# One instruction for all experts in the gates, and a ninth buffer in the final sum, of a graph network with mixture-of-experts layer

### What does this kernel compute?

```
agg    = segment_sum(msg, dst) + b_gat                    # 4 heads x 4 experts per node
scores = layernorm(agg, gamma, beta).reshape(M, 4, 4).mean(1)
topk_s, topk_i = top_k(scores, 2)
w      = softmax(topk_s)
for ei in range(4):
    g   = where(topk_i == ei, w, 0).sum(-1)
    out = out + g * (gelu(x @ W1[ei] + b1[ei]) @ W2[ei] + b2[ei])
return x + out
```

### What was edited?

The score, rank and gate arrays of the four experts become one array each, so that one instruction works on all four experts: one reduction adds up the heads, one comparison of all with all (masked to the pairs above the diagonal by a constant, `upper`) takes the place of six, two reductions make the ranks, and the gates are three instructions. The division by the number of heads moves into ScalarE's exponential. Three buffers made from the keys become parts of one, `flags`; its first part is a ninth slot of the ring, so `FR` is 9, and the next part holds the last tile, which is loaded with the first nine pairs and weighed before quad 0. `EARLY_TILES` stays 16. The last tile's store moves to behind load 17.

```diff
+        upper = sb("upper", [P, EXP, EXP])
+        own_rank = sb("own_rank", [P, EXP])
-        edge_idx = sb("edge_idx", [P, GW * GG * NCH], I32)
-        starts = sb("starts", [P, TG + 1])
-        inside = sb("inside", [P, TG + 1])
+        IDX_W = GW * GG * NCH
+        flags = sb("flags", [P, IDX_W + 2 * (TG + 1)])
+        edge_idx = flags[:, 0:IDX_W].bitcast(I32)
+        starts = flags[:, IDX_W:IDX_W + TG + 1]
+        inside = flags[:, IDX_W + TG + 1:IDX_W + 2 * (TG + 1)]
...
-                    + [mid[:, :], late[:, 0:PAIR]])
+                    + [mid[:, :], late[:, 0:PAIR], flags[:, 0:PAIR]])
+        tail_slot = flags[:, PAIR:PAIR + EXP * D].rearrange("p (e c) -> p e c", e=EXP)
...
-        quad_steps = lambda quad: EARLY_TILES + 10 * (quad + 1) + (EXP if quad == QUADS - 1 else 0)
+        quad_steps = lambda quad: EARLY_TILES + EXP + 10 * (quad + 1)
...
-                sp.wait_ge(fin_step, 2 * (q + 1) if q < FR else quad_steps((q - FR) // 2))
+                sp.wait_ge(fin_step, 2 * (q + 1) if q < EARLY_PAIRS else quad_steps((q - EARLY_PAIRS) // 2))
...
             for q in range(FR):
                 load_final(q, q)
+            sp.dma_start(tail_slot[0:TAIL, :, :], y_d[(NB - 1) * P:N, :, :]).then_inc(tail_in, 16)
             for q in range(PAIRS):
                 store_final(q)
                 if q + FR < PAIRS:
                     load_final(q + FR, q % FR)
-                if q == PAIRS - FR:
-                    sp.dma_start(fin_slot[0][0:TAIL, 0, :, :], y_d[(NB - 1) * P:N, :, :]).then_inc(fin_in[0], 16)
-            sp.dma_start(out[(NB - 1) * P:N, :], nodes[0:TAIL, (NB - 1) * NX:(NB - 1) * NX + D]).then_inc(fin_out, 16)
+                if q == EARLY_PAIRS:
+                    sp.dma_start(out[(NB - 1) * P:N, :], nodes[0:TAIL, (NB - 1) * NX:(NB - 1) * NX + D]).then_inc(fin_out, 16)
...
-                nc.scalar.activation(nv[13][:, part], nv[12][:, part], ACT.Exp).then_inc(dexp_ready, 1)
+                nc.scalar.activation(nv[4][:, part], nv[3][:, part], ACT.Exp, scale=1.0 / HEADS).then_inc(dexp_ready, 1)
...
+            V.memset(upper[:, :, :], 0.0)
+            for e in range(EXP):
+                V.memset(own_rank[:, e:e + 1], float(EXP - 1 - e))
...
+            for e in range(EXP - 1):
+                last = V.memset(upper[:, e, e + 1:], 1.0)
+            done(last)
...
-                for e in range(EXP):
-                    last = V.tensor_reduce(points[e], n4(w[1])[:, :, :, e], axis=AX.X, op=ALU.add)
-                done(last)
-                for e in range(EXP):
-                    V.tensor_scalar(points[e], points[e], 1.0 / HEADS, None, ALU.mult)
-                    last = V.memset(places[e], float(EXP - 1 - e))
-                done(last)
-
-                for a in range(EXP):
-                    for b in range(a + 1, EXP):
-                        done(V.tensor_tensor(v[0], points[a], points[b], ALU.is_ge))
-                        V.tensor_tensor(places[b], places[b], v[0], ALU.add)
-                        done(V.tensor_tensor(places[a], places[a], v[0], ALU.subtract))
...
+                done(V.tensor_reduce(points, w[1].rearrange("p (n h e) -> p e n h", h=HEADS, e=EXP), axis=AX.X, op=ALU.add))
+                done(V.tensor_tensor(beats, points.unsqueeze(2).to_broadcast([P, EXP, EXP, count]),
+                                     points.unsqueeze(1).to_broadcast([P, EXP, EXP, count]), ALU.is_ge))
+                done(V.tensor_tensor(beats, beats, upper[:, :, :].unsqueeze(3).to_broadcast([P, EXP, EXP, count]), ALU.mult))
+                V.tensor_reduce(places, beats.rearrange("p a b n -> p b n a"), axis=AX.X, op=ALU.add)
+                V.tensor_reduce(pick, beats.rearrange("p a b n -> p a n b"), axis=AX.X, op=ALU.add)
+                done(V.tensor_reduce(v[0], points.rearrange("p e n -> p n e"), axis=AX.X, op=ALU.max))
+                done(V.tensor_tensor(places, places, pick, ALU.subtract))
+                done(V.tensor_tensor(places, places, own_rank[:, :].unsqueeze(2).to_broadcast([P, EXP, count]), ALU.add))
+                done(V.scalar_tensor_tensor(out=pick, in0=places, scalar=1.0, in1=points, op0=ALU.is_equal, op1=ALU.mult))
+                done(V.tensor_reduce(v[3], pick.rearrange("p e n -> p n e"), axis=AX.X, op=ALU.add))
+                V.tensor_tensor(v[3], v[3], v[0], ALU.subtract).then_inc(d_ready, 1)
...
-                for e in range(EXP):
-                    done(V.scalar_tensor_tensor(out=v[2], in0=places[e], scalar=0.0, in1=v[0], op0=ALU.is_equal, op1=ALU.mult))
-                    done(V.scalar_tensor_tensor(out=gate_of[:, e, :], in0=places[e], scalar=1.0, in1=v[1], op0=ALU.is_equal, op1=ALU.mult))
-                    done(V.tensor_tensor(gate_of[:, e, :], gate_of[:, e, :], v[2], ALU.add))
+                over_experts = lambda a: a.unsqueeze(1).to_broadcast([P, EXP, count])
+                V.scalar_tensor_tensor(out=pick, in0=places, scalar=0.0, in1=over_experts(v[0]), op0=ALU.is_equal, op1=ALU.mult)
+                done(V.scalar_tensor_tensor(out=gate_of, in0=places, scalar=1.0, in1=over_experts(v[1]), op0=ALU.is_equal, op1=ALU.mult))
+                done(V.tensor_tensor(gate_of, gate_of, pick, ALU.add))
...
+            dve.wait_ge(tail_in, 16)
+            for e in range(EXP):
+                if e:
+                    dve.wait_ge(fin_step, steps_taken[0])
+                weigh(NB - 1, e, TAIL)
             for quad in range(QUADS):
-                if quad == QUADS - 1:
-                    dve.wait_ge(fin_in[0], 16 * (PAIRS // FR + 1))
-                    for e in range(EXP):
-                        if e:
-                            dve.wait_ge(fin_step, steps_taken[0])
-                        weigh(NB - 1, e, TAIL)
```

More of the change, by code:

```diff
@@ L221, in gnn_ffn_kernel @@
         nw = [over(NB * FEAT) for _ in range(3)]
-        nv = [over(NB) for _ in range(14)]
-        score = [over(NB) for _ in range(EXP)]
-        rank = [over(NB) for _ in range(EXP)]
+        nv = [over(NB) for _ in range(5)]
+        score, rank, chosen = over(EXP, NB), over(EXP, NB), over(EXP, NB)
         den = over(NB, HEADS)
@@ L371, in gnn_ffn_kernel @@
         EARLY_TILES = NODE_PARTS[1]
-        assert PAIRS % FR == 0 and NB % 2 == 1 and EARLY_TILES == 2 * FR
+        EARLY_PAIRS = EARLY_TILES // 2
+        assert EARLY_TILES % 2 == 0 and NB % 2 == 1 and EARLY_PAIRS <= FR and (PAIRS - EARLY_PAIRS) % 2 == 0
+        tail_in = s("tail_in")
         fin_in = [s(f"fin_in{j}") for j in range(FR)]
         gates_ready, diag_ready, fin_mul = s("gates_ready"), s("diag_ready"), s("fin_mul")
-        QUADS = (PAIRS - FR) // 2
-        PE_TILES = list(range(EARLY_TILES)) + [EARLY_TILES + 2 * q + 1 for q in range(PAIRS - FR)]
+        QUADS = (PAIRS - EARLY_PAIRS) // 2
+        PE_TILES = list(range(EARLY_TILES)) + [EARLY_TILES + 2 * q + 1 for q in range(PAIRS - EARLY_PAIRS)]
         DIAGS = 4
@@ L1666, in gates @@
                 v = [a[:, part] for a in nv]
-                points, places = [a[:, part] for a in score], [a[:, part] for a in rank]
+                points, places, pick = score[:, :, part], rank[:, :, part], chosen[:, :, part]
+                beats = w[0].rearrange("p (a b n) -> p a b n", a=EXP, b=EXP)
                 n4 = lambda a: a.rearrange("p (n h e) -> p n h e", h=HEADS, e=EXP)
@@ L1715, in gates @@
[L1715 to L1721, removed]
@@ L1722, in gates @@
-                V.tensor_tensor(v[12], v[12], v[0], ALU.subtract).then_inc(d_ready, 1)
+                done(V.tensor_reduce(points, w[1].rearrange("p (n h e) -> p e n h", h=HEADS, e=EXP), axis=AX.X, op=ALU.add))
+                done(V.tensor_tensor(beats, points.unsqueeze(2).to_broadcast([P, EXP, EXP, count]),
+                                     points.unsqueeze(1).to_broadcast([P, EXP, EXP, count]), ALU.is_ge))
+                done(V.tensor_tensor(beats, beats, upper[:, :, :].unsqueeze(3).to_broadcast([P, EXP, EXP, count]), ALU.mult))
@@ L1723, in gates @@
+                done(V.scalar_tensor_tensor(out=pick, in0=places, scalar=1.0, in1=points, op0=ALU.is_equal, op1=ALU.mult))
+                done(V.tensor_reduce(v[3], pick.rearrange("p e n -> p n e"), axis=AX.X, op=ALU.add))
+                V.tensor_tensor(v[3], v[3], v[0], ALU.subtract).then_inc(d_ready, 1)
                 dve.wait_ge(dexp_ready, m + 1)
-                done(V.tensor_scalar_add(v[0], v[13], 1.0))
+                done(V.tensor_scalar_add(v[0], v[4], 1.0))
                 done(V.reciprocal(v[0], v[0]))
-                done(V.tensor_tensor(v[1], v[13], v[0], ALU.mult))
@@ L1727, in gates @@
-                for e in range(EXP):
-                    done(V.scalar_tensor_tensor(out=v[2], in0=places[e], scalar=0.0, in1=v[0], op0=ALU.is_equal, op1=ALU.mult))
-                    done(V.scalar_tensor_tensor(out=gate_of[:, e, :], in0=places[e], scalar=1.0, in1=v[1], op0=ALU.is_equal, op1=ALU.mult))
-                    done(V.tensor_tensor(gate_of[:, e, :], gate_of[:, e, :], v[2], ALU.add))
```

(7 more changed lines are left out.)

### What does the profiler show before the change?

One profiled execution on the slowest core, in us unless ns is written; L12 is line 12 of the kernel. 1 busy time (PEld: TensorE's weight loads), 2 busy tenths in 40 slices (PEclk: granted clock), 3 DMA queues, 4 the chain that ended last, 5 costly groups with the idle time before them and its releaser, 6 DMA issues.

```text
span 3728.8 us, 50331 instructions
## 1 busy us (share of the span) xinstructions
PE 2503.6 (67%) x8581; PEld 1545.5 (41%) x8581; DVE 2056.9 (55%) x5714; ACT 1425.6 (38%) x4241; POOL 2631.8 (71%) x2760
## 2 busy tenths in 40 slices
PE   3776667676676766766766668766657676657555
PEld 2444444444444444444444435433334343334334
DVE  8767778787767677777767653323232322222236
ACT  5257566654444444444444313222122222122223
POOL 3467667777777777777777767777777777777760
PEclk8878888889888888788888878988889898889878
DMA  4134333334444444444444442221112221112146
GB/s 158 47 105 115 107 105 108 109 107 116 116 115 116 116 115 116 115 116 116 116 115 116 125 122 73 50 46 44 40 40 45 44 46 40 44 35 50 40 135 236
DMA packets 183450, 346.82 MB, mean 93 GB/s; under 512 B 50076, under 2 KB 115813, under 8 KB 183248
## 3 DMA queue, kind: packets, MB, share of 16 engines
q0 software_dynamic: 111008, 238.19, 25.6%
q1 hardware_dynamic: 70976, 105.23, 7.9%
q10 hardware_dynamic: 1264, 1.11, 0.1%
HBM read 284.17 MB, written 60.17 MB: 92 GB/s over the span
## 4 chain that ended last, share of the span: by engine, by line
POOL 38%; DMA 23%; issue 18%; DVE 8%; PE 7%; SPq 4%; ACT 1%; DVEq 1%; POOLq 0%; ACTq 0%
POOL big L701 27%; DMA gathered<-h_d,big 22%; POOL gathered L686 10%; PE ps L1040 4%; SPq L534 4%; DVE big L1463 1%; PE ps L961 1%; DVE big L1152 1%; DVE big L1153 1%; ACT junk L762 1%; DMA weights<-y_d 1%; PE ps L1117 1%; PE ps L985 1%; DVE big L1192 1%; PE ps L983 1%
## 5 line engine op out<-in xcount | busy, mean ns | idle before, releaser
L686 POOL DMA_INDIRECT gathered<-h_d,big x1564 | 1484.1, 949 | 521.7 <-issue 285.7
L1040 PE MATMUL ps<-gathered,mid 128*128 x3512 | 1270.7, 498 | 537.0 <-SPq L531 324.2
L701 POOL DMA_INDIRECT big<-tab_d,big x1073 | 1019.1, 950 | 327.0 <-issue 327.0
L1040 PEld LDWEIGHTS ps<-gathered,mid 128*128 128x128 f32 x3512 | 723.9, 228 | 906.7 <-issue 777.0
L1078 PE MATMUL ps<-late,weights 128*128 128x512 f32 (+1 forms) x832 | 406.9, 640 | 391.3 <-ACT gathered L887 384.8
L1463 DVE TENSOR_TENSOR big<-big,ps 128x280 f32 x878 | 387.7, 442 | 406.6 <-PE ps L1040 391.7
L751 ACT ACTIVATE ps<-big 128x576 f32<-128x576 f32 (+3 forms) x342 | 222.2, 650 | 690.4 <-DVEq L1503 612.5
L1586 DVE COPY big<-edge_idx 128x30 int32 x33 | 6.9, 208 | 801.2 <-DMA big<-tab_d,big 801.2
L1440 DVE SCALAR_TENSOR_TENSOR mid<-ps,big,step_rows 128x256 f32<-128x256 f32 x878 | 415.0, 473 | 38.2 <-DVE big L1153 23.4
L1078 PEld LDWEIGHTS ps<-late,weights 128*128 128x128 f32 x832 | 165.5, 214 | 609.5 <-ACT gathered L887 415.2
L1087 PE MATMUL ps<-weights,gathered 128*128 128x256 f32 x1568 | 391.6, 393 | 39.1 <-ACT gathered L887 39.1
(11 more groups left out here) (303 smaller groups left out, 1953.7 us busy)
## 6 DMA issues: line engine op xcount, KB each, us to landing
gathered<-h_d,big POOLq DMA_INDIRECT x1564
y_d<-mid SPq DMA_DIRECT2D x48, 512.0 KB, 2.8
big<-tab_d,big POOLq DMA_INDIRECT x1073, 2.3
sums_d<-big SPq DMA_DIRECT2D x35, 360.0 KB, 2.3
weights<-y_d SPq DMA_DIRECT2D x12, 1024.0 KB, 9.7
h_d<-gathered SPq DMA_DIRECT2D x25, 280.0 KB, 2.2
xT_d<-gathered SPq DMA_DIRECT2D x25, 256.0 KB, 2.0
big<-in_x SPq DMA_DIRECT2D x3, 2048.0 KB, 10.3
```

Of the source, the lines that this page charges most:

```text
L686: nc.gpsimd.indirect_dma_start(gathered[:, n % RING, t, :], None, h_d[:, :], bass.IndirectOffsetOnAxis(ap=tile_cols[c][:, at:at + 1], axis ...
L701: nc.gpsimd.indirect_dma_start(edge_ring[:, g, q, :], None, tab_d[:, :], bass.IndirectOffsetOnAxis(ap=gat_slot[:, g, q:q + 1], axis=0)).th ...
L1040: last = nc.tensor.matmul(ps_step[k % PRING], onehot[:, k % RING, t, :], flat[:, bass.ds(slot + t * DX, DX)], start=(t == 0), stop=(t == W ...
```

### How long did it take before?

| | us |
|---|---|
| runs: lowest, median, highest of 3 | 3729.0, 3733.0, 3733.98 |
| the profiled execution's own time | 3730.54 |
| its span, first to last instruction | 3728.8 |
| busy: POOL, PE, DVE, PEld, ACT | 2631.8, 2503.6, 2056.9, 1545.5, 1425.6 |
| first call of `gates`, from its first instruction to the first diagonal | 3601.77 to 3621.31 |
| second call, the same | 3645.65 to 3670.85 |
| last quad of the final sum ends | 3722.62 |

### What happened to the run time?

The edit hardly moved the run time (-0.45%).

The changed kernel takes 3715.18 us (median of 5 runs, 3712.80 to 3717.35) beside 3731.98 for the kernel before (5 runs, 3729.0 to 3733.98): ratio 0.9955, interval 0.9941 to 0.9970, so 16.8 us less. In a repeat among the experiments it was 3713.22 beside 3734.13, ratio 0.9941 (0.9928 to 0.9955), 20.9 us less. The forecast was 3715, from a sum of 17.7.

The account below looks back on a forecast made before the run. GpSimd's gathers fill most of the span, untouched; the change acts behind the last one. Gates 5.1 plus final sum 12.6 make 17.7 us off the profiled 3730.54, giving 3712.8, or 3715 against the median; range 3707 to 3723.

Parts of the forecast that it names:

- Second call of `gates`: Second gates call, 33 tiles: 0.8 us saved in scores and ranks, 1.85 in the gate part, 2.7 in all.
- rival A: Gates and final sum cheaper than costed: unpenalised strides, early sums, evenly spread tail store; 22.8 us saved, 3710; chance 0.13.
- First call: First gates call, 16 tiles: 4.1 us saved, of which 2.4 arrive, as the second call awaits gathered sums.
- (1): Final sum: the tail leaves the end, so the last quad can start with pair 23; 9.5 us saved.
- (2): Final sum: one pair less in the last stage's queue; 3.2 us saved if the queue is the bound throughout.
- (3): Final sum: the tail's store moves behind load 17, ahead of loads 18 to 23; 1.9 us lost, bounds 0.3 and 3.8.
- rival B: Final sum: stores set the pace, the queue is not shorter, pair 23 lands where it did; 3718; chance 0.14.
- (4): Behind the last add: two stores remain instead of three; 1.8 us saved, between 0.4 and 2.4.
- The cover: Ahead of the final sum: the ninth load and tail's load, 10.2 us, fit into the DMA queue's idle time.
- rival D: Ahead of all quads: the tail's load lands late and VectorE waits; each microsecond past 3667 costs one; chance 0.02.
- C: Rival on both calls' strided reductions: wider strides cost more; 3718 in the mild case (0.09), slower than before (0.03).
- Any stretch ahead of 3590: Sign of failure, before the last stages: the prediction is wrong if any stretch ahead of 3590 moves.

Follow-up runs that it names:

- e6_inorder: Changed kernel with the score and both rank reductions reading in address order, summing other elements than the reference's; one run, 3719.3 us beside 3739.26 for the kernel before.
- e3_eight: Changed kernel without the ninth ring slot, the tail still weighed ahead of quad 0; 3717.99 us beside 3734.27 for the kernel before, ratio 0.9955.
- e4_store_end: Changed kernel with the tail's store back at the very end; 3715.54 us beside 3734.27 for the kernel before, ratio 0.9948.
- e7_adds: Changed kernel with the adds of tiles 12 to 15 moved into the second call of gates; 3719.67 us beside 3739.26 for the kernel before, ratio 0.9946.

### Why it came out as forecast, and where it did not

From the first gather to the end the change saved 17.7 us in its first profile and 20.0 in the repeat; the sum was 17.7. That the sum is met in the first is partly luck, as errors in four parts cancel: 1.83 us for 2.4 from the first call, 2.92 for 2.7 from the second, 10.11 for 10.8 up to the last add, and 2.85 for 1.8 behind it.

- **Second call of `gates`**: forecast 2.7 saved, measured 25.20 - 22.28 = 2.92. The strided price was the right choice: 1.03 to 1.08 us where 1.06 was put down, and rival A's 0.71 is what `e6_inorder` shows without stride. Score and gate parts came to 6.53 and 0.93 for 6.8 and 0.95.
- **First call**: it is 4.35 us shorter (4.1 forecast, 4.7 at most), and as forecast not all arrives. Seen from the first gather, the second call starts 1.83 us earlier (2.4 forecast), and it starts by a wait for the gathered sums of 0.97 us, which land 5.50 us after the last gather (5.3). So the mechanism is the one that was named, the landing, and 2.5 of the 4.35 us do not arrive. The wait of 0.97 us is only a part of them, because VectorE itself comes to the second call later than forecast: the first call starts 0.33 us later after the first gather (25.31 for 24.98), and the early tiles take 1.22 us longer, mostly PE's second tile at the lower clock. The prediction had no term for that; it costs nothing here, as the sums land later still. Over all kernels with the new gates and the old place of the adds that wait is 0.8 to 2.0 us and the call starts 1.5 to 2.5 earlier.
- **Constants**: nothing that can be seen: they are eight, not nine, of 0.06 to 0.07 us each, and VectorE's wait ahead of the first router block is 3.80 us with them (3.52 before).
- **(1), (2), (3), to the last add**: 9.5 + 3.2 - 1.9 = 10.8 forecast; measured 51.77 - 41.66 = 10.11, in the repeat 11.73. Term (1) can be read by itself, as the time from PE's start on pair 23 to the last add: 51.77 - 38.37 = 13.40 before, 41.66 - 37.70 = 3.96 after, so 9.44 for 9.5. The ninth slot is 2.3 to 3.9 (`e3_eight`). The tail's store in the middle of the queue is the mean of four profiles with it (37.70, 36.08, 36.07, 36.46: 36.58) less that of four without the dip (33.96, 33.96, 34.05, 33.99: 33.99), so 2.6 us, by profile 2.1 to 3.7: the 1.9 was too small, within its bounds of 0.3 and 3.8. The rate of the tail's load was taken for the price, though other transfers ran beside that load. Pair 23 at 37.70 us is for that reason close to the 38 that the prediction set as the sign of rival B; without the dip it comes at 34.0. The Trainium skill, DMA: Bandwidth & Descriptors, section "Why a DMA increments its semaphore by 16 and not by 1", spreads a transfer over the largest number of engines up to 16 that divides its slowest dimension, so 106 rows over two and 96 rows over sixteen; the share of 0.14 of the store of 106 rows by itself, the dip with it (0.73, 227 GB/s) and none with 96 and 10 (1.05, 402 GB/s) agree.
- **(4), the end behind the last add**: 1.8 forecast, at most 2.4; measured 6.18 - 3.33 = 2.85. This is the term that was mis-sized most, beyond its own bound. `e4_store_end` and its repeat, with the store back at the end, give 6.07 and 6.04 for 3.33 and 3.31: it is that store, 2.7 us, where 1.4 for the transfer and 0.45 for its issue had been put down. The sum was not of one piece here: it had the same transfer at 1.9 in (3). Together (3) and (4) come to about nothing, as they did on paper: in the changed kernel the move of the store is neither gain nor loss.
- **The cover**: the loads of the ninth pair and the tail ended by 3628.9, where the share is back at 0.11 and 12 GB/s, a microsecond ahead of the first store (issued at 3630.02), and nothing waited for the tail: rival D fell, as did B by `e3_eight`, A by the 1.03 to 1.08 us of a strided reduction and the 2.6 us of the tail's store, and C by the equal prices of the three steps.
- **"Any stretch ahead of 3590"** did not hold as a sign: the profile moved there by 4.4 us, which is most likely spread between executions and not the change, so a stage is better timed from an event at its own start.

### What carries over to other kernels?

When a stage ends on one left-over piece, load it first and work it off where the engine waits anyway; here that was 9.4 us for one more buffer, found among arrays whose life had ended. Before counting the saving of an earlier stage, ask which transfer its successor needs: here 2.5 of the 4.35 us that the first call saved did not arrive, as the second call needs sums that land 5.5 us after the last gather. A transfer of 106 rows in a full queue costs far more than its bytes; cut into 96 and 10 rows it cost nothing that could be seen in two profiles, though no median shows the gain.

### What the chip showed that was not expected

- A store of 106 rows of 1 KB by itself had a DMA share of 0.13 to 0.14, two engines of 16. Among stores and loads of 128 rows it took the queue down to 227 GB/s for 3 us and cost 2.1 to 3.7 us, where its bytes alone are 0.3 us at 410 GB/s. In pieces of 96 and 10 rows nothing was seen of it in that place.
- A reduction's stride costs the same at 16, 132 and 528 bytes: 1.08, 1.03 and 1.04 us for 528 elements, 0.70 in order.
- PE begins the final sum at a granted clock of 0.50 (1.2 GHz of 2.4), after a stretch in which it was busy for 1.21 of 18.90 us; in `e7_adds` it stays there for 6 us, busy for 1.58 of the first 3 and for all of the next 3, and is at 1.00 9 us after the first diagonal. In the changed kernel the chain of waits goes through PE there for 5.95 us before it reaches quad 0's weighings.
